# Straight code for the expert slots, and the rank matmuls moved from the end of one step into the next

### What does this kernel compute?

```python
h = tok(x)                                   # (128, 169, 128)
h = h + attention(layernorm(h))              # strictly causal, per image
xt = layernorm(h).reshape(-1, 128)           # 21632 tokens
probs = softmax(xt @ Ws + bs)                # 8 experts
routes = argmax(probs)                       # one expert per token
y = gelu(xt @ W1[e] + b1[e]) @ W2[e] + b2[e]
h = h + y[routes] * max(probs)
```

### What does the change do?

Two things are changed. The hardware loop over expert slots is gone on PE, ScalarE (ACT), DVE and POOL: all 96 slot steps are written out (the loads of rows by SyncE keep their loop), and PE reads a packed word every 8 slots, ahead of the first product of that slot. And the ranks of a batch are computed by PE one step later (e+4 in place of e+3), between the attended rows and the projections to queries and keys; DVE reads them in the same step e+4 as before, but after its low halves of queries and keys.

```diff
@@ VectorE, step n
-                    if placing is not None:
-                        read_ranks(placing)
                     if choosing is not None and placing is None:
                         read_logits(choosing)
...
                     if n < TRIPLES:
                         qk_low(n)
+                    if placing is not None:
+                        read_ranks(placing)
                     if 0 <= n - 1 < TRIPLES:
                         add_attended(n - 1)
@@ TensorE, step n
                     if 0 <= n - 1 < TRIPLES:
                         attend(n - 1)
+                    if (b := batch_ending(n - 4)) is not None:
+                        ranks(b)
                     if n + 1 < TRIPLES:
                         queries_keys(n + 1)
...
                     if 0 <= n - 1 < TRIPLES:
                         transposes(n - 1)
-                    if (b := batch_ending(n - 3)) is not None:
-                        ranks(b)
...
-                experts.rest(pe, experts_step, STEPS - EXPERTS_AT, load_words)
+                experts.rest_unrolled(experts_step, STEPS - EXPERTS_AT)
@@ Experts (the same call for ACT, DVE and POOL)
-    def rest(self, eng, step, first, round_begins=lambda i: None):
-
-        for n in range(first, self.PEEL):
-            self.peeled(step, n)
-        loops = (SLOTS - self.PEEL) // SLOT_UNROLL
-        with eng.Fori(0, loops) as i:
-            round_begins(i)
-            for j in range(self.PEEL, self.PEEL + SLOT_UNROLL):
-                step(i, j, lambda lag: True)
-        for n in range(self.PEEL + SLOT_UNROLL * loops, SLOTS + self.LAST):
-            step(loops, n - SLOT_UNROLL * loops, lambda lag, n=n: n - lag < SLOTS)
+    def rest_unrolled(self, step, first):
+
+        for n in range(first, SLOTS + self.LAST):
+            step(0, n, lambda lag, n=n: lag <= n < SLOTS + lag)
...
-        def load_words(i):
-
-            for half in range(2):
-                words[half] = load_word(SLOT_UNROLL * i + self.PEEL - self.LAST + 8 * half - EARLY_SLOTS, RUN)
...
+        def expert_of(s):
+            first = max(at for at in words if at <= s)
+            return (words[first] >> 3 * (s - first)) & (EXPERTS - 1)
...
             if live(2):
-                up(i, j - 2, expert_of(i, j - 2))
+                if (j - 2) % SHORT == 0:
+                    load_word(j - 2)
+                up(i, j - 2, expert_of(j - 2))
```

More of the change, by code:

```diff
@@ L1019, in _ @@
                         experts.peeled(experts_step, n - EXPERTS_AT)
-                experts.rest(act, experts_step, STEPS - EXPERTS_AT)
+                experts.rest_unrolled(experts_step, STEPS - EXPERTS_AT)
             @block.vector
@@ L1296, in _ @@
                         experts.peeled(experts_step, n - EXPERTS_AT)
-                experts.rest(dve, experts_step, STEPS - EXPERTS_AT)
+                experts.rest_unrolled(experts_step, STEPS - EXPERTS_AT)
             @block.tensor
@@ L1413, in ranks @@
                     last.then_inc(s_rk, 1)
-                experts_step, load_words = experts.tensor(pe, s_rk_read)
+                experts_step = experts.tensor(pe, s_rk_read)
                 queries_keys(0)
@@ L1619 @@
     LAST = 4
-    PEEL = 28
     COUNT, JUMPS, COLUMNS, ROW, WORDS_AT = 6, 7, 8, 9, 10
@@ L1716, in store @@
                     bounds_check=last_row, oob_is_err=False).then_inc(s_st[j % OUT_RING], 16)
-        self.rest(pool, lambda i, j, live: live(4) and store(i, j - 4), 0)
+        self.rest_unrolled(lambda i, j, live: live(4) and store(i, j - 4), 0)
         for s in range(SLOTS - OUT_RING, SLOTS):
@@ L1811, in step @@
         def step(i, j, live):
-            peeled = isinstance(i, int) and i == 0
             if live(0):
@@ L1816, in step @@
                 low(i, j - 1)
-            if peeled and j == self.COUNT:
+            if j == self.COUNT:
                 plan.count(dve, last_run)
-            if peeled and j == self.JUMPS:
+            if j == self.JUMPS:
                 plan.jumps(dve)
-            if peeled and j == self.COLUMNS:
+            if j == self.COLUMNS:
                 plan.later_columns(dve)
@@ L1824, in step @@
                 gelu_low(i, j - 3)
-            if peeled and j == self.ROW:
+            if j == self.ROW:
                 plan.later_table(dve)
@@ L1828, in step @@
                 finish(i, j - 4)
-            if peeled and j == self.WORDS_AT:
+            if j == self.WORDS_AT:
                 plan.words(dve)
@@ L1882, in down, with load_word @@
             last.then_inc(s_down, 1)
-        words, straight = [None, None], {}
-        def load_word(at, digits):
-            return pe.value_load(table[0:1, 2, bass.ds(at, 1)], min_val=0, max_val=EXPERTS ** digits - 1)
-        def load_words(i):
-            for half in range(2):
-                words[half] = load_word(SLOT_UNROLL * i + self.PEEL - self.LAST + 8 * half - EARLY_SLOTS, RUN)
-        def load_straight(s):
-            if s in (0, SHORT):
+        words = {}
+        def load_word(s):
+            if s < EARLY_SLOTS:
@@ L1897, in load_straight @@
                 if s == 0:
                     pe.wait_ge(plan.s_early_words, 1)
-                straight[s] = load_word(WORDS + s, SHORT)
-            elif s in (EARLY_SLOTS, EARLY_SLOTS + 8, SLOTS - RUN):
+                at, digits = WORDS + s, SHORT
+            else:
                 if s == EARLY_SLOTS:
                     pe.wait_ge(plan.s_words, 1)
[L1903 to L1913, removed]
+                s = min(s, SLOTS - RUN)
+                at, digits = s - EARLY_SLOTS, RUN
@@ L1915, in step @@
+            words[s] = pe.value_load(table[0:1, 2, bass.ds(at, 1)], min_val=0, max_val=EXPERTS ** digits - 1)
+        def expert_of(s):
+            first = max(at for at in words if at <= s)
+            return (words[first] >> 3 * (s - first)) & (EXPERTS - 1)
         def step(i, j, live):
-            peeled = isinstance(i, int) and i == 0
             if live(1):
-                if peeled and j == self.ROW + 1:
+                if j == self.ROW + 1:
                     pe.wait_ge(plan.s_later, 1)
@@ L1920, in step @@
                 transposes(i, j - 1)
-            if isinstance(i, int):
-                s = SLOT_UNROLL * i + j
-                load_straight(s - 2 if s < SLOTS else SLOTS - RUN if s == SLOTS else None)
             if live(2):
-                up(i, j - 2, expert_of(i, j - 2))
-            if peeled and j == self.ROW:
+                if (j - 2) % SHORT == 0:
+                    load_word(j - 2)
+                up(i, j - 2, expert_of(j - 2))
+            if j == self.ROW:
                 plan.later_row_of_columns(pe)
@@ L1928, in step @@
             if live(4):
-                down(i, j - 4, expert_of(i, j - 4))
-        return step, load_words
+                down(i, j - 4, expert_of(j - 4))
+        return step
 def build(nc, out, **a):
```

### What did one profiled run look like?

One profiled execution on the slowest core, in us unless ns is written; L12 is line 12 of the kernel. 1 busy time (PEld: TensorE's weight loads), 2 busy tenths in 40 slices (PEclk: granted clock), 3 DMA queues, 4 the chain that ended last, 5 costly groups with the idle time before them and its releaser, 6 DMA issues.

```text
span 837.3 us, 26846 instructions
## 1 busy us (share of the span) xinstructions
PE 759.6 (91%) x8148; PEld 697.3 (83%) x8149; DVE 718.5 (86%) x2548; ACT 647.8 (77%) x1424; POOL 587.9 (70%) x660
## 2 busy tenths in 40 slices
PE   3689999999679899999999999699999999999992
PEld 3679999999558798888887788589989899898992
DVE  5889999999868978879799888799888898888881
ACT  1768999999776676777766775589989899898991
POOL 2749999999600452765765777777777777777774
PEclk9799999999889999999999999799999999999997
DMA  8997988886221441333332235333333323333210
GB/s 344 420 361 272 324 311 321 317 313 250 83 70 39 139 115 51 116 100 97 113 92 73 81 94 131 89 107 105 85 93 92 91 75 89 89 89 86 71 46 4
DMA packets 71659, 122.21 MB, mean 146 GB/s; under 512 B 11890, under 2 KB 59467, under 8 KB 68744
## 3 DMA queue, kind: packets, MB, share of 16 engines
q1 hardware_dynamic: 59144, 98.09, 35.2%
q0 software_dynamic: 12416, 22.87, 8.4%
HBM read 85.86 MB, written 36.12 MB: 146 GB/s over the span
## 4 chain that ended last, share of the span: by engine, by line
PE 46%; DVE 16%; issue 5%; POOL 4%; ACT 1%; DVEq 0%; POOLq 0%; ACTq 0%
POOL out L1712 4%; PE bank L1859 4%; PE bank L1880 4%; PE bank L1861 4%; PE bank L1879 4%; PE bank L1860 4%; PE bank L1881 4%; DVE attn_payload L1100 3%; PE bank L1371 3%; PE bank L1374 2%; PE bank L1847 2%; PE bank L1396 2%; DVE attn_qk_lo L1038 2%; DVE attn_bn_stats L1111 1%; PE bank L1383 1%
## 5 line engine op out<-in xcount | busy, mean ns | idle before, releaser
L936 POOL DMA_INDIRECT rows_by_expert<-attn_payload,attn_row_index x171 | 184.3, 1078 | 145.3 <-DVE attn_row_index L1243 95.6
L1712 POOL DMA_INDIRECT out<-hnT x184 | 215.5, 1171 | 56.1 <-issue 46.3
L1743 ACT ACTIVATE hnT<-bank,b_sb 128x256 f32<-128x256 f32 x368 | 144.2, 483 | 1.0 <-DVE hnT L1795 0.6
L693 PE MATMUL bank<-tok_scaled_weights,tok_x_row 128*128 128x128 f32 x1192 | 140.6, 275 | 0.3 <-ACT tok_scaled_weights L363 0.3
L693 PEld LDWEIGHTS bank<-tok_scaled_weights,tok_x_row 128*128 128x128 f32 x1192 | 138.9, 192 | 1.7 <-DVE tok_scaled_weights L607 0.6
L1795 DVE TENSOR_TENSOR hnT<-hnT 128x1024 f16<-128x1024 f32 x92 | 112.7, 1224 | 19.4 <-ACT hnT L1752 16.7
L1879 PE MATMUL bank<-w_hi,hnT 128*128 x736 | 129.2, 219 | 0.0
L1881 PE MATMUL bank<-w_hi,hnT 128*128 x736 | 128.9, 219 | 0.0
L1880 PE MATMUL bank<-w_lo,hnT 128*128 x736 | 128.8, 219 | 0.0
L451 POOL TENSOR_SCALAR tok_scaled_weights<-tok_w,tok_gamma 128x128 f32<-128x128 f32 x169 | 114.8, 691 | 13.4 <-PE bank L678 9.5
L363 ACT ACTIVATE tok_scaled_weights<-tok_w,tok_gamma 128x128 f32<-128x128 f32 x358 | 113.5, 395 | 2.9 <-PE bank L693 2.8
(11 more groups left out here) (236 smaller groups left out, 2185.1 us busy)
## 6 DMA issues: line engine op xcount, KB each, us to landing
tok_x_row<-x_tiles SPq DMA_DIRECT2D x11, 3328.0 KB, 12.3
hnT<-rows_by_expert SPq DMA_DIRECT2D x92, 132.0 KB, 2.2
h_rows<-tok_h_row SPq DMA_DIRECT2D x13, 832.0 KB, 12.5
hnT<-x_img SPq DMA_DIRECT2D x7, 1352.0 KB, 17.1
attn_h_in<-h_rows SPq DMA_DIRECT2D x42, 192.0 KB
attn_w_ffn_f<-w SPq DMA_DIRECT2D x8, 512.0 KB, 4.7
tok_x_row<-x_tiles SPq DMA_DIRECT2D x2, 1536.0 KB, 31.4
out<-hnT POOLq DMA_INDIRECT x184
```

Of the source, the lines that this page charges most:

```text
L693: last = nc.tensor.matmul(o, tile(t, k), wg[:, t % 4, k, :], start=False, stop=k == TILES_IN - 1 and i == n - 1)
L936: nc.gpsimd.indirect_dma_start(out=kept.by_expert[:, :], out_offset=bass.IndirectOffsetOnAxis(ap=idx[0:rows, b % 4, TILES * j + k:TILES * ...
L1712: nc.gpsimd.indirect_dma_start(out=self.out[:, :], out_offset=bass.IndirectOffsetOnAxis(ap=pay[:, j % SLOT_UNROLL, k, D + 3:D + 4].bitcast ...
L1743: last = nc.scalar.activation(g[:, j % 2, c, :], up_ps[j % 2][c // 2][:, c % 2 * SLOT:(c % 2 + 1) * SLOT], ACT.Gelu, bias=kept.b1[:, bass. ...
```

### How fast was the old version?

| what | before |
|---|---|
| time, median of 3 runs (lowest, highest) | 839.35 us (837.48, 841.55) |
| the profiled execution: its time / its span | 839.65 us / 837.3 us |
| busy over the span: PE, DVE, ACT, POOL | 91%, 86%, 77%, 70% |
| instructions | 26846 |
| PE idle before transposes L1847 of an expert slot, put down to "issue" | 8.7 us, 8 times |
| PE's share of the chain that ended last | 46% |

### What happened to the run time?

The edit hardly moved the run time (-0.38%).

The changed kernel takes 836.68 us (median of 20 runs, 836.29 to 837.91), the kernel before 839.75 us (20 runs, 837.48 to 842.55). The ratio is 0.9962 with a 95% interval of 0.9956 to 0.9968: 3.1 us faster, surely, and a quarter of what was forecast. The profiled execution has a span of 834.7 us, 2.6 us less than before; the medians of the spans are 834.85 and 837.3 us, 2.45 us apart, so about 0.6 us of the 3.1 lie outside the span, and no trace shows them.

What follows compares the result with a forecast made beforehand. The prediction took TensorE to bound the kernel in attention and the looped slots, so only its gaps could be won. It summed 6 + 2 + 3.5 = 11.5 us and expected 828 us, between 823 and 836 us.

Steps and rivals of the forecast that it cites:

- TensorE bounds the kernel in both places: Attention and looped slots: TensorE is busy 91.85 of 95 us and 200.71 of 205 us, so only its gaps can be won.
- Ranks one step later, 6 us won in attention: Attention: rank matmuls one step later no longer wait for the one-hot table; 7.7 us of waits less 1.5 us given back.
- The 7.7 us of waits for the one-hot table: Attention: ten waits of TensorE's rank matmuls, 13.2 us for all 11 less the longest of 5.5 us.
- the give-back: Attention: 1.5 us of waits returned because VectorE's reading of the ranks now stands ahead of the attended rows.
- 2 us at the end of attention: TensorE's 5.54 us wait until 532.03 us: at most about 2.3 us winnable, as the next slot's rows limit it; 2 taken.
- 3.5 us from the loop's rounds: Expert slots: unrolling removes the loop's four gaps, 4.0 us; reading a word every 8 slots may return 0.5 us.
- The way to the other side: Expert slots: straight code keeps TensorE 93.5% busy against 97.9%, 9.7 us more; 0.05 for slower by over 0.5%.
- The 844 us given for this way: Kernel's end if 205 us become 214.7 in straight slots and new VectorE waits eat the attention part.

### Why was the prediction wrong?

The prediction said 828 us, with a range from 823 to 836 us; 836.68 us was measured. It added up what TensorE would win, 11.5 us, and took all of it for the kernel's. TensorE won 12.8 us; that this is near 11.5 is in part luck, as the terms were off both ways: the attention part won less than was said, the slots more.

**The main cause of the outcome: GpSimd's queue of scatters and stores set the end, before and after the change.** TensorE's last matmul came 12.8 us earlier (809.2 for 822.0 us), the last store only 2.7 us earlier (825.15 for 827.81 us). With the second store of each slot left out in both kernels, the changed kernel was 12.4 us faster than the kernel before (824.18 and 836.62 us); with all stores it is 3.1 us faster.

Step by step:

- **"TensorE bounds the kernel in both places": this is the step that failed.** TensorE was busy 200.7 of 205 us in the looped slots, and I took the busiest engine for the bound. GpSimd, at 163.3 us busy, seemed to have 40 us to spare. But each of its 137 stores there had a fixed 0.30 us ahead of it that counts as idle; together they fill 204.4 of the 205 us. Both engines were near their limit, and GpSimd ended last: with half of its stores left out, the kernel before became 3.1 us faster, and its last store came 4.0 us earlier. So a microsecond won on TensorE was not one won for the kernel.
- **Ranks one step later, 6 us won in attention:** the last values of attention started 4.6 us earlier on TensorE, 0.5 us of which were there before attention began, so 4.1 us. The 7.7 us of waits for the one-hot table were gone, but TensorE now waited 2.5 us for exponentials and 1.8 us for the ranks just read. The sign of the give-back was right, its size (1.5 us) was too small. GpSimd got its last unbroken run of scatters 3.3 us earlier, which then took 2.7 us longer.
- **2 us at the end of attention (of a wait of 5.5 us; the rest would go to a wait for the next slot's normalised rows):** about right. The first slot's second product started 6.3 us earlier, 1.7 us more than the last values. A wait of 2.9 us for the second slot's normalised rows took the place of the 5.5 us one.
- **3.5 us from the loop's rounds (four gaps of 4.0 us in all, 0.5 us given back for reading packed words):** too small, for TensorE. Its last matmul was 12.8 us earlier and the first slot 6.3 us, so 6.5 us came from the slots. One round took TensorE 49.6 us (615.26 to 664.84 us) and the same 16 slots in straight code 47.8 us; the visible idle time of 0.8 to 1.2 us at a round's start was only a part of it. Alone, the straight code brought TensorE's end forward by 6.4 us and the kernel 2.0 us. Of these, 1.3 us are of the span: the first store came 0.4 us earlier and the 184 stores took 269.2 us for 270.3 us, 0.7 of these 1.1 us in the last 19 slots. The other 0.6 us are outside the span and stay unexplained.
- **The way to the other side, straight code that feeds TensorE less well:** it did not come. From 575 to 780 us TensorE has no gap left. The gaps in the straight slots from 545 to 575 us are there as before (28.07 us busy for 28.06), where VectorE plans the later slots. The 844 us given for this way do not follow from its terms: 9.7 us more on 839.4 us are 849 us, and only with 2 and 3.5 us taken off 844, though the loop's gaps were already in the 9.7 us.
- **What kept TensorE's gain from the end:** a store that starts while VectorE runs its 1.23 us subtraction for GELU's low half is held until 0.84 us after its end and takes 1.39 us, against 0.97 us. In straight code every second store meets it, so a slot costs GpSimd 2.98 us, as much as TensorE's 2.99 us, and its lag behind the finished rows stays at 15.3 us; the stores of six and a half slots are left at TensorE's end. In the kernel before, where a slot of the loop took TensorE 3.09 us, the lag fell from 9.3 us in the 17th slot to 3.3 us in the 81st: the faster slots took this time to catch up away. With the subtraction cut to a quarter (0.43 us) and all stores kept, the kernel took 822.95 us, 13.7 us less than the changed kernel: TensorE's gain arrives when these collisions are gone.

That the scatters took longer after the move is measured in the traces; that VectorE's denser work in attention is the reason rests on their timing only. In the three kernels with the ranks in their old place, the scatters that started after 456 us took 6.8 to 6.9 us more than 0.97 us each would make, in the four with the ranks moved 9.5 to 10.9 us. The longest in the changed kernel took 2.64 us (start, duration, engine, line, work):

```profile
497.98 0.67 DVE L1032 TENSOR_TENSOR attn_x_lo<-hnT,attn_x_hi 128x507 f16<-128x507 f32 x1
498.06 2.64 POOL L936 DMA_INDIRECT rows_by_expert<-attn_payload,attn_row_index  x1 [0.30 <-issue]
498.56 1.28 DVE L1038 SCALAR_TENSOR_TENSOR attn_qk_lo<-attn_tanh_qk,attn_qk_hi 128x507 f16<-128x507 f32 x2
499.75 0.25 DVE L1217 TENSOR_TENSOR attn_ranks<-bank,run 128x96 f32<-128x96 f32 x1
```

It ended at 500.70 us, 0.86 us after the three operations with two SBUF inputs that ran back to back until 499.84 us. In the new order VectorE reads the ranks only after these, so it runs into them without a pause. No run here separates this from other shifts in time.

### What carries over to other kernels?

Before a gain on the busiest engine is booked for the kernel, add to every other engine's busy time what its issue costs per instruction: a queue with "idle 0.3 us" before each of its stores and no longer wait has no time left, whatever its share says (163.34 us busy and 137 times 0.30 us were 204.4 of 205 us here). Look at the last engine that works: if stores go on after the last slot's results are there, the producer has slack to give away, and a faster producer only lengthens the queue. And where GpSimd's indirect transfers are that bound, VectorE's long operations on two SBUF inputs are part of their cost.

### What did the runs show of the hardware?

- An indirect store issued by GpSimd took 0.97 us and a fixed 0.30 us before it, 1.275 us in all, with no VectorE operation running. A store that started within VectorE's subtraction of two SBUF tensors (1.23 us) and took longer by it ended 0.83 to 0.85 us after it. Scatters that started within other operations on two SBUF tensors ended 0.84 to 0.89 us after the operation. Where two or more of these followed without a pause, some scatters were held to the end of the row, as the one of 2.64 us, and others only by the first: in the changed kernel the scatter at 474.01 us took 1.40 us and ended 0.89 us after the first of two. No run shows what decides it.
- It worked one way. In the changed kernel with half the stores, the subtraction that started 0.20 us after a store took its usual 1.23 us, and the store its 0.97. From 575 to 780 us 67 subtractions started within a store there, and none took more than 1.23 us:

```profile
699.99 0.97 POOL L1704 DMA_INDIRECT out<-hnT  x1 [2.02 <-DVE hnT L1770]
700.19 1.23 DVE L1787 TENSOR_TENSOR hnT<-hnT 128x1024 f16<-128x1024 f32 x1
```

The section of "SBUF — State Buffer" in the Trainium skill named above says that whichever of the two starts first gets the ports and the other fully blocks. The first half agrees with the trace; that VectorE would be blocked by a running store is not seen here, and the measurement decides for this kernel.

- Four rounds of a hardware loop of 16 slots cost TensorE some 6 us against straight code of the same slots, more than the 4.0 us that its idle time showed.
